# Rounding order, bias pairs and an inverse root on GpSimd in a two-layer-norm feed-forward loop

## The edit

Three things in the second block. GpSimd takes the inverse root of the second norm (a power and two refining steps), while VectorE makes its first pass; GpSimd's issue of the loads of x moves behind its store of the result. ScalarE's order changes: the first Gelu and Square of tile n come before the four roundings of tile n-1, and the other three after them; VectorE takes the end of tile n-1 and the roundings ahead of the first norm of tile n+2. TensorE makes the two bias steps of a chunk next to each other and first, on two different row groups.

```diff
--- before.py
+++ after.py
@@ -98,6 +98,8 @@
         s_sq = SEM("s_sq")
         s_h1f = SEM("s_h1f")
         s_vsc = SEM("s_vsc")
+        s_var = SEM("s_var")
+        s_rstd = SEM("s_rstd")
         s_r2 = SEM("s_r2")
         s_q2 = SEM("s_q2")
         s_qt = [SEM(f"s_qt{c}") for c in range(4)]
@@ -528,6 +530,8 @@
             OUTF = S("outf", [128, 2, D], F32)
             GT = S("gt", [128, 2, 2, 4], F32)
             TA = S("ta", [128, 16], F32)
+            VE = S("ve", [128, 2, 2], F32)
+            NW = S("nw", [128, 4], F32)
             ST_S2 = S("st_s2", [128, 2], F32)
             ST_D2 = S("st_d2", [128, 2], F32)
             PP = [stB.enter_context(nc.psum_tensor(f"pp{b}", [128, 1024], F32)) for b in range(3)]
@@ -553,6 +557,28 @@
                     g.wait_ge(s_xo[n % 4], 16 * (n // 4 + 1))
                     g.dma_start(rows(out_h, n), OUTF[:, n % 2, :], accum_op=A.add).then_inc(s_acc[n % 2], 16)
 
+                def newton(n):
+
+                    r = n % 2
+                    y = VE[:, r, 1:2]
+                    g.wait_ge(s_var, n + 1)
+                    g.tensor_scalar(NW[:, 1:2], VE[:, r, 0:1], 1e-5, None, A.add)
+                    g.tensor_scalar(NW[:, 2:3], VE[:, r, 0:1], 0.5, 0.5e-5, A.mult, A.add)
+                    g.drain()
+                    g.tensor_tensor(y, NW[:, 1:2], NW[:, 0:1], A.pow)
+                    t = NW[:, 3:4]
+                    for i in range(2):
+                        g.drain()
+                        g.tensor_tensor(t, y, y, A.mult)
+                        g.drain()
+                        g.tensor_tensor(t, t, NW[:, 2:3], A.mult)
+                        g.drain()
+                        g.tensor_scalar(t, t, -1.0, 1.5, A.mult, A.add)
+                        g.drain()
+                        m = g.tensor_tensor(y, t, y, A.mult)
+                    m.then_inc(s_rstd, 1)
+
+                g.memset(NW[:, 0:1], -0.5)
                 for n in range(4):
                     store_x(n)
                 for n in (4, 5):
@@ -560,10 +586,12 @@
                 for n in (4, 5):
                     store_x(n)
                 for n in range(NTL + 1):
+                    if n < NTL:
+                        newton(n)
+                    if n >= 1:
+                        accumulate(n - 1)
                     if n + 6 < NTL:
                         next_x(n + 6)
-                    if n >= 1:
-                        accumulate(n - 1)
                     if n + 6 < NTL:
                         store_x(n + 6)
                 for r in range(2):
@@ -604,24 +632,13 @@
                     v.tensor_scalar(TA[:, 2:4], TA[:, 0:2], 1.0 / 4096.0, None, A.mult)
                     v.drain()
                     v.scalar_tensor_tensor(TA[:, 4:5], TA[:, 2:3], TA[:, 2:3], TA[:, 3:4], A.mult, A.subtract)
+                    v.drain()
+                    v.tensor_scalar(VE[:, r, 0:1], TA[:, 4:5], -1.0, 0.0, A.mult, A.max).then_inc(s_var, 1)
                     v.scalar_tensor_tensor(U2[:, r, :], H1[:, r, :], TA[:, 2:3], G2[:, :],
                                            A.subtract, A.mult).then_inc(s_h1f, 1)
                     v.drain()
-                    v.tensor_scalar(TA[:, 5:6], TA[:, 4:5], -1.0, 0.0, A.mult, A.max)
-                    v.drain()
-                    v.tensor_scalar(TA[:, 6:7], TA[:, 5:6], 1e-5, None, A.add)
-                    v.tensor_scalar(TA[:, 7:8], TA[:, 5:6], 0.5, 0.5e-5, A.mult, A.add)
-                    v.drain()
-                    v.tensor_scalar(TA[:, 8:9].bitcast(I32), TA[:, 6:7].bitcast(I32), 1, None, A.logical_shift_right)
-                    v.drain()
-                    v.tensor_scalar(TA[:, 9:10].bitcast(I32), TA[:, 8:9].bitcast(I32), -1.0, SEED, A.mult, A.add)
-                    for _ in range(3):
-                        v.drain()
-                        v.scalar_tensor_tensor(TA[:, 10:11], TA[:, 9:10], TA[:, 7:8], TA[:, 9:10], A.mult, A.mult)
-                        v.drain()
-                        v.scalar_tensor_tensor(TA[:, 9:10], TA[:, 10:11], 1.5, TA[:, 9:10], A.subtract, A.mult)
-                    v.drain()
-                    v.scalar_tensor_tensor(U2[:, r, :], U2[:, r, :], TA[:, 9:10], BL2[:, :], A.mult, A.add)
+                    v.wait_ge(s_rstd, n + 1)
+                    v.scalar_tensor_tensor(U2[:, r, :], U2[:, r, :], VE[:, r, 1:2], BL2[:, :], A.mult, A.add)
                     v.drain()
                     v.reduce_max(TA[:, 11:12], U2[:, r, :], axis=AX, apply_absolute_value=True)
                     v.drain()
@@ -651,13 +668,12 @@
 
                 for n in range(NTL):
                     ln2(n)
+                    if n >= 1:
+                        finish(n - 1)
+                    quant2(n)
                     if n + 2 < NTL:
                         ln1_scales(v, n + 2)
-                    quant2(n)
-                    if n + 2 < NTL:
                         ln1_quant(v, n + 2)
-                    if n >= 1:
-                        finish(n - 1)
                 finish(NTL - 1)
 
             @blkB.scalar
@@ -687,17 +703,20 @@
 
                 for n in range(NTL):
                     gelu(n, 0)
+                    square(n, 0)
+                    if n >= 1:
+                        for c in range(4):
+                            round2(n - 1, c)
                     gelu(n, 1)
-                    square(n, 0)
+                    square(n, 1)
                     gelu(n, 2)
-                    square(n, 1)
+                    square(n, 2)
+                    if 1 <= n < NTL - 1:
+                        act_r1(sc, n + 1)
                     gelu(n, 3)
-                    square(n, 2)
                     square(n, 3)
-                    for c in range(4):
-                        round2(n, c)
-                    if n + 2 < NTL:
-                        act_r1(sc, n + 2)
+                for c in range(4):
+                    round2(NTL - 1, c)
 
             @blkB.tensor
             def _(t):
@@ -708,15 +727,16 @@
                         g = 4 * n + c
                         if g >= 3:
                             t.wait_ge(s_gel, g - 2)
+                        o = [PP[g % 3][:, 0:512], PP[g % 3][:, 512:1024]]
                         for h in range(2):
-                            o = PP[g % 3][:, 512 * h:512 * (h + 1)]
+                            p, q = 32 * ((2 * c + h) % 4), 512 * ((2 * c + h) // 4)
+                            t.matmul(o[h], XF1[p:p + 1, r, 8, :], B1R[p:p + 1, q:q + 512],
+                                     start=True, stop=False)
+                        for h in range(2):
                             for k in range(8):
-                                t.matmul(o, XF1[:, r, k, :],
-                                         W1T[:, k, 1024 * c + 512 * h:1024 * c + 512 * (h + 1)],
-                                         start=(k == 0), stop=False)
-                            mm = t.matmul(o, XF1[32 * c:32 * c + 1, r, 8, :],
-                                          B1R[32 * c:32 * c + 1, 512 * h:512 * (h + 1)],
-                                          start=False, stop=True)
+                                mm = t.matmul(o[h], XF1[:, r, k, :],
+                                              W1T[:, k, 1024 * c + 512 * h:1024 * c + 512 * (h + 1)],
+                                              start=False, stop=(k == 7))
                         mm.then_inc(s_m1, 1)
 
                 def second(n):
@@ -763,7 +783,7 @@
         "b2": lay(f(L0_ffn_b2).reshape(8, 128).T),
         "ln1g": rep(L0_ffn_ln1_g),
         "ln1b": rep(L0_ffn_ln1_b),
-        "b1": lay(f(L0_ffn_b1).reshape(4, D)),
+        "b1": lay(f(L0_ffn_b1).reshape(2, 4, 512).transpose(1, 0, 2)).reshape(4, D),
         "ln2g": rep(L0_ffn_ln2_g),
         "ln2b": rep(L0_ffn_ln2_b),
     }
```

## The program it belongs to

```python
def reference(x, gamma, w_qkva, ln1_g, ln1_b, w1, b1, ln2_g, ln2_b, w2, b2):
    xn = layernorm(x)
    # gated scan: q, kv, a = rmsnorm(xn) @ w_qkva.T ; s_t = sigmoid(a_t) * s_(t-1) + kv_t
    attn = q * s
    # feed-forward, activations rounded to 8 bits, weights to -1, 0, 1
    h = layernorm(xn) * ln1_g + ln1_b
    h = bitlinear(h, w1, b1)          # 1024 -> 4096
    h = gelu(h)                       # exact
    h = layernorm(h) * ln2_g + ln2_b  # over 4096
    h = bitlinear(h, w2, b2)          # 4096 -> 1024
    return x + attn + h
# bitlinear(x, w, b): s = 127 / max(max|x| of the row, 1e-5)
#   round(x * s) / s  times  the weights rounded to three values, plus b
```

## Baseline

| what | value |
|---|---|
| time, three runs | 1619.04, 1618.95, 1568.78 us (median 1618.95) |
| the profiled execution's own time | 1568.59 us |
| its span (slowest core; cores from 1547.7) | 1566.7 us |
| TensorE busy | 1383.1 us, 88% |
| VectorE busy | 1067.5 us, 68% |
| ScalarE busy | 745.9 us, 48% |
| GpSimd busy | 166.1 us, 11% |
| chain that ended last: VectorE / TensorE / ScalarE | 31% / 12% / 6% |
| one Gelu (L671), Square (L679), rounding (L686) | 1103, 1047, 1230 ns |
| one pass L607, pass L624, maximum L626 | 4478, 4485, 4420 ns |

### One profiled run, no edit

The page is one execution under the profiler, slowest core; times in us unless marked ns, Lnnn a source line. Parts: engine busy times, 40 slices in busy tenths (PEclk is TensorE's granted clock), DMA queues, the critical chain, the costliest instruction groups (busy, mean ns, idle before and its releaser), DMA issues.

```text
span 1566.7 us, 19812 instructions; the slowest of 8 cores (1547.7 to 1566.7 us)
## 1 busy us (share of the span) xinstructions
PE 1383.1 (88%) x6113; PEld 577.8 (37%) x6148; DVE 1067.5 (68%) x1611; ACT 745.9 (48%) x1058; POOL 166.1 (11%) x292
## 2 busy tenths in 40 slices
PE   2799887888976999999999999999999999999984
PEld 1344443333432333333333333333333333333331
DVE  4864455677655667777767777677777777776772
ACT  2268776776823443335443345533445433445331
POOL 2122222222200000000000000000000000000000
PEclk9899998999988899999999999999999999999996
DMA  8787787669535365544554445554455644434423
GB/s 251 214 263 241 247 276 280 212 226 311 195 90 158 78 101 114 82 82 95 110 107 97 82 82 105 106 116 82 82 95 110 113 91 82 82 65 81 74 47 60
DMA packets 256855, 211.06 MB, mean 135 GB/s; under 512 B 212208, under 2 KB 220400, under 8 KB 256496
## 3 DMA queue, kind: packets, MB, share of 16 engines
q0 software_dynamic: 41024, 149.97, 33.0%
q1 hardware_dynamic: 215728, 59.84, 21.9%
HBM read 118.55 MB, written 41.94 MB: 102 GB/s over the span
## 4 chain that ended last, share of the span: by engine, by line
DVE 31%; PE 12%; DVEq 11%; issue 9%; ACT 6%; ACTq 0%; POOL 0%; POOLq 0%
PE pp L714 9%; DVE u L624 9%; DVE ta L626 9%; DVEq L609 9%; ACT h L671 3%; ACT u L679 3%; DVE u L141 2%; DVE u L138 2%; DVE tl L143 2%; PE pp L717 2%; DVE ta L620 1%; PE p L730 1%; DVE ta L622 1%; ACT u L686 1%; DVE ta L606 0%
## 5 line engine op out<-in xcount | busy, mean ns | idle before, releaser
L714 PE MATMUL pp<-w1t,xf 128*128 128x512 fp8e4 x2048 | 499.6, 388 | 73.5 <-ACT h L671 64.7
L730 PE MATMUL p<-w2t,qx2f 128*128 128x512 fp8e4 x2048 | 449.9, 381 | 14.0 <-DVE outf L649 14.0
L686 ACT ACTIVATE u<-u,cst,st_s 128x1024 f32<-128x1024 f32 x128 | 148.4, 1230 | 566.1 <-DVEq L632 566.1
L512 PE MATMUL pa<-xrf,wqt 128*128 128x512 bf16 x1501 | 353.3, 394 | 9.5 <-DVE wqt L327 3.4
L714 PEld LDWEIGHTS pp<-w1t,xf 128*128 128x128 bf16 x2048 | 184.7, 99 | 323.9 <-issue 141.2
L730 PEld LDWEIGHTS p<-w2t,qx2f 128*128 128x128 bf16 x2048 | 198.2, 98 | 257.6 <-issue 24.8
L512 PEld LDWEIGHTS pa<-xrf,wqt 128*128 128x128 bf16 x1536 | 153.9, 101 | 196.8 <-issue 34.1
L671 ACT ACTIVATE h<-pp,st_d 128x1024 bf16<-128x1024 f32 x128 | 141.0, 1103 | 31.6 <-PE pp L717 31.6
L364 DVE TENSOR_TENSOR_SCAN ks<-af,state,pa 128x512 f32<-128x512 f32 x64 | 81.8, 1278 | 99.6 <-ACT af L454 55.5
L602 DVE TENSOR_REDUCE ta<-gt 128x2 f32<-128x8 f32 x32 | 5.2, 161 | 211.1 <-ACT u L679 211.1
L624 DVE SCALAR_TENSOR_TENSOR u<-u,ta,bl 128x4096 f32<-128x4096 f32 x32 | 143.5, 4485 | 2.7 <-issue 0.4
(11 more groups left out here) (101 smaller groups left out, 958.8 us busy)
## 6 DMA issues: line engine op xcount, KB each, us to landing
xb<-x POOLq DMA_DIRECT2D x64, 512.0 KB, 4.4
wst<-w POOLq DMA_DIRECT2D x44, 512.0 KB, 7.6
u<-w POOLq DMA_DIRECT2D x42, 512.0 KB, 7.5
out<-xb POOLq DMA_DIRECT2D x32, 512.0 KB, 7.9
out<-outf POOLq DMA_DIRECT2D x32, 512.0 KB, 6.6
g<-w POOLq DMA_DIRECT2D x21, 512.0 KB, 7.3
bl<-w POOLq DMA_DIRECT2D x21, 512.0 KB, 7.4
at_scr<-atb SPq DMA_DIRECT2D x16, 512.0 KB, 6.1
```

Of the source, the lines that this page charges most:

```text
L512: mm = t.matmul(PS[3 * (s % 2) + q][:, :], WQT[:, 3 * j + q, c, :], XRF[:, i % 2, c, :], start=(c == 0), stop=(c == 7))
L686: sc.activation(u, u, ACT.Identity, bias=CST[:, 0:1], scale=ST_S2[:, r:r + 1]).then_inc(s_r2, 1)
L714: t.matmul(o, XF1[:, r, k, :], W1T[:, k, 1024 * c + 512 * h:1024 * c + 512 * (h + 1)], start=(k == 0), stop=False)
L730: mm = t.matmul(P2[:, 512 * h:512 * (h + 1)], QX2F[:, r, k, :], W2T[:, k, 512 * h:512 * (h + 1)], start=(k == 0), stop=(k == 31))
```

## A guess before measuring

TensorE (29.6 to 30.5 us a tile) and the others' loop (near 29.5 us plus GpSimd's overrun) were taken as about equally long; at 30.7 us, 2.6 us saved over 32 tiles is 83 us, 1568 to 1485 us, range 1450 to 1540 us.

## Timing with the edit

Change in run time: +0.84%.

The changed kernel took 1580.34 us (median of 5 runs, 1576.64 to 1583.52); the ratio to the kernel before is 1.0084, 95% interval 1.0067 to 1.0100: 0.8% slower, where 1485 us had been forecast. The ratio goes by executions without a die at a lowered clock; those of before lie near 1568 us, its median of 1618.95 us does not.

The account below looks back on a forecast made before the run.

Parts of the forecast that it names:

- The 2.9 us of the root leave VectorE's chain if GpSimd is done within the first pass: Second norm, each tile: moving the inverse root to GpSimd takes 2.9 us off VectorE, if done within about 4.5 us.
- GpSimd's serial steps take some 10 us instead of 4.5: Strongest rival, GpSimd's root: unpriced serial steps take some 10 us, the longer loop ends at 1600 us; chance of slower 0.06.
- Or they start late behind GpSimd's transfers: Same rival's other form: GpSimd's root steps start late behind its transfers, ending at 1600 us; chance of slower 0.06.
- The bias pairs save 0.7 to 1.6 us a tile: TensorE's first product: pairing bias steps saves 0.18 to 0.40 us a pair, 0.7 to 1.6 us a tile.
- The Gelu wait of 1.7 us goes: TensorE's one wait per tile for a Gelu, 1.7 us on average, should go through ScalarE's and VectorE's reordering.
- Near 29.5 us a tile for the loop of the others, 29.6 to 30.5 us for TensorE: Tile time: norm 15, roundings 4.6, first norm 5, its rounding 1.2, last Gelu and square near 29.5 us; TensorE 29.6 to 30.5.
- the 30.7 us a tile of the forecast: Second-half loop over 32 token tiles: the time taken per tile after the change, 2.6 us less than 33.3 us.

## Review

### Why the prediction was wrong

The main cause of the measured outcome: GpSimd's root does not run beside VectorE's first pass. Its first step, 0.23 us long when nothing is in its way, stood 4.3 us until the pass ended, and this hold goes away with the second tensor that the pass reads from SBUF. Beside a pass of the same 4.47 us that reads one tensor (gain left out, and GpSimd's store of x moved behind the root), the kernel took 1454.75 us instead of 1580.34 us. The same move of the store with the old pass gave 1569.35 us, so with the store moved the second tensor is worth some 115 us. The pass that reads one tensor is another kind of instruction, too; no run parts this from the missing tensor.

- **The 2.9 us of the root leave VectorE's chain if GpSimd is done within the first pass.** This is the step that failed. GpSimd's eleven serial steps need about 4.2 us, which would have fitted the pass of 4.5 us; but the first was held until the pass ended, and the second pass waited 3.97 us or more in every tile. The 2.9 us were read from a long tile; in 26 of 32 tiles VectorE's own root took 2.59 us, 2.68 us from pass to pass. With a further 0.2 us for the step that hands the variance over ahead of the first pass, VectorE's chain became some 1.7 us longer a tile (4.14 - 2.68 + 0.2) instead of 2.9 us shorter. With the root put back on VectorE and all else as changed, the kernel took 1518.05 us (ratio 0.968); with it on GpSimd, 1580.34 us (ratio 1.008).
- The prediction had no row for how GpSimd works beside a VectorE pass, and treated the two engines as independent. The Trainium skill has the rule, on the page "SBUF — State Buffer", section "Who interferes with whom": a VectorE instruction with two SBUF inputs contends with a GpSimd instruction that reads SBUF, and one with a single input, outside the faster modes, does not. This case's runs agree: the first step took 4.31 us beside the pass with two tensors, 0.23 us beside a maximum and beside a subtraction that each read one.
- **GpSimd's serial steps take some 10 us instead of 4.5.** The forecast's strongest rival, at 1600 us, with a chance of 0.06 for slower. In the tile at 793.93 us the eleven steps did take 8.3 us from first start to last end, but not by their own length: 4.1 us of it was the hold.
- **Or they start late behind GpSimd's transfers.** The second half of that rival is real: GpSimd issues the store of x ahead of the next root, and that store waits for a load that can take 10 us. In the later tiles VectorE waited 18 us in sum beyond 4.13 us each for that reason. With the store moved behind the root these are gone, and the kernel takes 1569.35 us, ratio 1.0008 (0.9998 to 1.0018). This part looks small, 11 us, only because most stores land while the root is held anyway: with a maximum of one tensor as first pass the same move was worth 84 us (1538.86 to 1454.63 us). Alone the maximum took 41 us off and the move of the store 11 us, both together 126 us.
- **The bias pairs save 0.7 to 1.6 us a tile.** The mechanism was right and the size just above the range: 4 x (4.30 - 3.88) = 1.7 us, and TensorE's work is 29.5 us a tile. Nothing of it shows in the time while VectorE's chain is longer.
- **The Gelu wait of 1.7 us goes.** It went; a wait for the transposed roundings (69.5 us between 700 and 1500 us, against 40.9 us for Gelu before) took its place, since the roundings came late. It shrinks with VectorE's chain: between 700 and 1400 us it was 61.1 us in the changed kernel and 5.0 us with the one-tensor subtraction as first pass and the store moved.
- **Near 29.5 us a tile for the loop of the others, 29.6 to 30.5 us for TensorE.** TensorE's term held, a little below its range: with a maximum as first pass and the store behind the root, tiles took 29.4 us, the chain all TensorE, and the time was 1454.63 us. The others' loop was not far off, but its sum does not come out: the terms listed, with a Gelu of 1.10 and a Square of 1.05 us, add up to 28.0 us, not 29.5. An estimate from the runs is 29.0 us (the 33.0 us a tile with the held root and the store moved, its wait of 4.15 us cut to 0.16). That the mis-added sum lies near it is luck. Without the failed step the 30.7 us a tile of the forecast were too cautious, and 1454.75 us lies near the low end of the range of 1450 to 1540 us.

The new order, with GpSimd's loads of x behind its store of the result, and the bias pairs together are worth 50 us (1568.1 to 1518.05 us with the root on VectorE). They were not run apart, so how the 50 us divide stays open; in that kernel TensorE still waits 37.4 us for the transposes between 700 and 1400 us, which suggests the order.

### What to carry to other kernels

Work moved to GpSimd "beside" a VectorE pass may not run beside it: here it did so next to a pass that reads one tensor from SBUF (first step 0.23 us) and not next to one that reads two (4.31 us). Look first at the operands of what it is to run next to, then at its length. A small step on GpSimd that others wait for should not stand behind a transfer of its own queue; put issues that wait, or that are fresh, behind it. Two delays that overlap hide each other, so try their remedies together as well as one by one. When a change has three parts, an early run of each part that rests on an untested premise is cheap: one part here hid a gain of 3% of the others.

### What the runs showed of the hardware that was not expected

- The hold lasts as long as the pass still runs, even for one column of 128 values: 4.31 us when the step started at the beginning of the pass, 0.44 us when it started 0.36 us before its end.
- By these times GpSimd's first `drain` behind a transfer that it has issued lasts until that transfer has landed. In the changed kernel, the first tile aside, the power step, which has that drain ahead of it, began 0.41 us after the step before it where the last store had landed by then, though it had been issued as little as 0.8 us ahead of the root. In eight tiles the store landed later; there the power began 0.96 to 4.61 us after the step before it, and in each 0.27 us behind the landing. With a maximum as first pass it began within 0.3 us behind the landing in 25 of the 26 such tiles. With the store moved away the later tiles show 0.24 to 0.54 us, but for one (2.97 us, in the kernel with the one-tensor subtraction): there a load of x had taken 10.8 us to land, and the power again began 0.27 us behind it.
- In the first tile the power began 8.3 to 8.5 us after the step before it in all five kernels with the root on GpSimd, whichever transfers stood ahead of it, and these had landed 4 to 9 us before. It is the first power of the program; what it waited for is not shown.
- GpSimd's serial small steps take 0.33 to 0.35 us each with their drain, the power 0.57 us: the whole root of eleven steps takes 4.2 us, against 2.6 us for VectorE's, which has eleven, too (in six tiles 2.9 us).
- Two single-row bias steps on different row groups, next to each other and first, cost 0.42 us less per chunk than two apart; a pair is shown with the 0.39 us that a single step had. Which of the three (row groups, neighbours, place) does it is not shown.
